# Four graph layers on one core: the transposes of a group's rows moved one group later, their staging one group further ahead

## What was changed

PE now does the products of group i, then the transposes of group i-2, then the tile that belongs to group i-1; the transposes of the last two groups follow behind the loop. ScalarE stages three groups ahead of its copy instead of two. The buffers (four for the staged `h`, four for the scans' results, four for the transposed rows, four PSUM banks for the products and two for the transposes), the loads, the stores and VectorE's order stay as they are.

```diff
-                for i in range(2):
+                for i in range(3):
                     stage_list(i)
                 for i in range(NGR):
                     n = z * NGR + i
-                    if i + 2 < NGR:
-                        stage_list(i + 2)
+                    if i + 3 < NGR:
+                        stage_list(i + 3)
                     act.wait_ge(group_T, n + 1)
...
                 for i in range(NGR):
                     group_gather(z, i)
+                    if i >= 2:
+                        group_rows(z, i - 2)
                     if i:
-                        group_rows(z, i - 1)
                         if (i - 1) // IG < ZITEMS[z]:
                             item_tiles(ZFIRST[z] + (i - 1) // IG, TILES[(i - 1) % IG])
-                group_rows(z, NGR - 1)
+                for i in range(NGR - 2, NGR):
+                    group_rows(z, i)
```

## The program it belongs to

```python
def _max_agg_conv(x, src, dst, W, b, n_nodes):
    h = jnp.einsum('nd,od->no', x, W) + b
    m = jax.ops.segment_max(h[src], dst, num_segments=n_nodes)
    return jnp.where(jnp.isneginf(m), 0.0, m)

for i in range(N_LAYERS - 1):
    x = _max_agg_conv(x, src, dst, Ws[i], bs[i], n)
    x = jax.nn.silu(x)
x = _max_agg_conv(x, src, dst, Ws[N_LAYERS - 1], bs[N_LAYERS - 1], n)
...
x = _layernorm(x + _L0_gnn_ref(x, edge_index, L0_gnn_Ws, L0_gnn_bs), axis=-1)
x = _layernorm(x + _L1_gnn_ref(x, edge_index, ...), axis=-1)
x = _layernorm(x + _L2_gnn_ref(node_type_100, x, edge_index, ...), axis=-1)
x = _layernorm(x + _L3_gnn_ref(x, edge_index, ...), axis=-1)
```

## Baseline

| | |
|---|---|
| time, median of 3 runs | 6802.99 us (6796.04 to 6825.17) |
| profiled execution, its own time | 6840.12 us |
| span of the profile | 6838.4 us |
| granted TensorE clock, mean | 0.751 |
| PE busy | 4061.4 us, 59% |
| VectorE busy | 4791.8 us, 70% |
| ScalarE busy | 3678.9 us, 54% |
| GpSimd busy | 4036.3 us, 59% |
| line 1146, PE, products | 1289.3 us busy, 4992 instructions |
| line 1158, PE, transposes | 568.4 us busy, 3328 instructions |
| line 1844, VectorE, scans | 1057.6 us busy, 828 instructions |

### Its profile

One profiled execution on the slowest core, in us unless ns is written; L12 is line 12 of the kernel. 1 busy time (PEld: TensorE's weight loads), 2 busy tenths in 40 slices (PEclk: granted clock), 3 DMA queues, 4 the chain that ended last, 5 costly groups with the idle time before them and its releaser, 6 DMA issues.

```text
span 6838.4 us, 72247 instructions
## 1 busy us (share of the span) xinstructions
PE 4061.4 (59%) x17778; PEld 2247.3 (33%) x17778; DVE 4791.8 (70%) x10492; ACT 3678.9 (54%) x5811; POOL 4036.3 (59%) x3913
## 2 busy tenths in 40 slices
PE   1276767657777887887886243343134333229798
PEld 1154444434444554554554011111111111114453
DVE  7887777777776876777777577777577777676612
ACT  0287878834544654554564566676266666315300
POOL 4377777735564764665667777777677777610000
PEclk6577777778988997998998555555555555559899
DMA  4266666658886886886886343444244444364265
GB/s 139 91 220 206 218 206 217 217 145 261 268 260 185 267 262 178 262 265 192 262 270 198 109 124 121 125 124 130 78 124 124 130 125 139 107 272 158 96 240 211
DMA packets 591532, 1252.19 MB, mean 183 GB/s; under 512 B 98658, under 2 KB 318552, under 8 KB 577682
## 3 DMA queue, kind: packets, MB, share of 16 engines
q1 hardware_dynamic: 452642, 929.31, 39.7%
q0 software_dynamic: 138480, 318.26, 17.3%
HBM read 732.89 MB, written 815.78 MB: 226 GB/s over the span
## 4 chain that ended last, share of the span: by engine, by line
POOL 38%; PE 24%; issue 15%; DVE 11%; DMA 8%; ACT 2%; SPq 1%; ACTq 0%; POOLq 0%; DVEq 0%; PEldq 0%
POOL GS L717 33%; PE PS L1146 10%; PE PS L1372 4%; PE PS L1158 4%; DMA GS<-srt_src 4%; POOL ad_e L717 3%; PE PS L1343 2%; PE PS L1348 2%; DMA vrow<-GS 2%; DVE xT L1844 2%; POOL R L717 2%; PE PS L1173 1%; DVE X L1400 1%; DVE xT L2162 1%; DVE GS L1400 1%
## 5 line engine op out<-in xcount | busy, mean ns | idle before, releaser
L717 POOL DMA_INDIRECT GS<-table,idx x2352 | 2414.0, 1026 | 870.1 <-issue 714.8
L1146 PE MATMUL PS<-GS 128*128 128x512 fp8e4 x4992 | 1289.3, 397 | 144.9 <-issue 92.9
L1844 DVE TENSOR_TENSOR_SCAN xT<-GS,xT,PS 128x512 f32<-128x512 bf16 x828 | 1057.6, 1277 | 383.0 <-PE PS L1146 377.6
L1173 PE MATMUL PS<-X,xT 128*128 128x512 bf16 x1616 | 558.9, 462 | 1032.2 <-DVE xT L1400 739.3
L923 ACT COPY GS<-PS 128x512 f32<-128x512 f32 x832 | 487.5, 586 | 762.6 <-PE PS L1158 736.3
L717 POOL DMA_INDIRECT ad_e<-vrow,Hx x600 | 647.1, 1078 | 319.2 <-issue 176.2
L717 POOL DMA_INDIRECT R<-vrow,Hx x600 | 626.4, 1044 | 353.0 <-DMA vrow<-GS 177.8
L909 ACT COPY GS<-GS 128x768 bf16 x832 | 691.3, 832 | 187.5 <-issue 117.4
L1146 PEld LDWEIGHTS PS<-GS 128*128 128x128 bf16 x4992 | 493.8, 102 | 670.5 <-issue 191.1
L897 ACT ACTIVATE X<-edges,key_col 128x800 bf16<-128x800 int16 x756 | 706.9, 948 | 3.5
L900 ACT ACTIVATE X<-X,small 128x800 bf16<-128x800 bf16 x756 | 705.2, 946 | 0.0
(11 more groups left out here) (446 smaller groups left out, 6521.9 us busy)
## 6 DMA issues: line engine op xcount, KB each, us to landing
adj<-aggT SPq DMA_DIRECT2D x209, 1600.0 KB
vrow<-GS SPq DMA_DIRECT2D x832, 256.0 KB
GS<-adj SPq DMA_DIRECT2D x100, 1600.0 KB, 7.3
runs<-GS SPq DMA_DIRECT2D x112, 952.0 KB
GS<-srt_keep SPq DMA_DIRECT2D x208, 512.0 KB, 5.8
GS<-hot_rows SPq DMA_DIRECT2D x156, 512.0 KB, 7.7
runs<-GS SPq DMA_DIRECT2D x112, 448.0 KB
runs_cf<-GS SPq DMA_DIRECT2D x112, 448.0 KB
```

The source lines that it names most:

```text
L717: gp.indirect_dma_start(out=dst, out_offset=None, in_=src, in_offset=bass.IndirectOffsetOnAxis(ap=ix, axis=0)).then_inc(s, 16)
L1146: ins = nc.tensor.matmul(PS[:, i % 4, :], h_stage[i % 4][:, (m * SPLIT + q) * D:(m * SPLIT + q + 1) * D], hot[i % 8][:, m * GR:(m + 1) * G ...
L1173: ins = nc.tensor.matmul(PS[:, bank + j, 0:n_col], lo_hot[:, t, :], keys[t][:, 512 * j:512 * j + n_col], start=(t == 0), stop=(t == GE - 1))
L1844: vec.tensor_tensor_scan(V_sb[b], keep_row[i % 8], PS[:, b, :], V_sb[(i - 1) % 4][:, GR - 1:GR] if i else -BIG, ALU.min, ALU.max).then_inc ...
```

## Measured

The kernel now needs 4.4% more time.

The changed kernel takes 7102.33 us (median of 4 runs, 7094.17 to 7118.56) where the kernel before takes 6810.63 us (median of 4 runs, the three given above and one more, 6796.04 to 6825.17): a ratio of 1.0443, 95% interval 1.0403 to 1.0483. It is slower by 292 us.

A forecast was written before the change was run, and what follows sets the result against it. It took the kernel to run in step with its quad loads, 8.4 us per quad. A loop of 10.4 us, half counted, adds 155 us over three passes, the first pass 10, to the kernel before: 6965 us, range 6870 to 7070.

The forecast's parts named there:

- The step that said the load is just in time: Third list pass: PE waits 0.47 us for the next quad, whose load took about 7.1 us; the period is 8.4 us.
- The step that closed the loop: SyncE's late store: second load issued 3.3 us after G(4Q)'s start (products of group 4Q), was 1.3; with 7.1 to landing, 10.4 us per quad.
- its range: An idler PE may be granted a lower clock; not priced, only left within the range of 6870 to 7070 us.
- The step that took half: Three list passes: other waits hide part of the 2.0 us longer loop, so 1.0 us over 156 quads, 155 us.
- The step on the first list pass: First list pass: the late store comes level with the second scan, adding 0.2 us to 52 quads, 10 us.
- The other side: Strongest rival: loads land sooner, late store costs nothing, PE spared half of 61 us scan waits per pass; about 6710 us; faster: 0.07.

## Looking back

### Why the direction was right and the size was wrong

**The cause.** The change makes the kernel 292 us slower (7102.33 us against 6810.63) because SyncE issues the load of each quad, that is, of the one-hot columns of four groups, behind a store of transposed rows in one stream, and the change makes those rows one group later. In the quads read one by one the load is therefore issued 3.4 us after the quad's first products instead of 1.3, and PE waits for it at the next quad: in 142 of 150 quads of the changed kernel the next products start within 0.15 us of the load's landing. Two runs show it from both sides. With PE's new order kept and only the load put ahead of the store the kernel took 6807.58 us, ratio 0.9972 (0.9952 to 0.9992) to the kernel before. With PE's old order and only the load put one store later it took 7247.93 us, and its last three list passes were 591, 602 and 602 us, where the changed kernel has 584, 587 and 575 and the kernel before 493, 498 and 486. ScalarE's half of the change, alone, gave a ratio of 1.0000 (0.9980 to 1.0021).

The Trainium skill, "Trainium Architecture — The Big Picture", section "Inside one NeuronCore", says that each engine has its own instruction stream and that engines meet only through semaphores. The trace agrees: no statement of SyncE was changed, and yet the time from the last scan that a load has to wait for to the issue of that load went from 0.31 to 5.01 us in the mean (150 quads). What is held back is the load that stands behind the store, which needs nothing of ScalarE's copy.

**The step that said the load is just in time: right for most quads.** It read one quad of the kernel before, where PE ran without a pause and then waited 0.47 us, with 7.1 us from the load's issue to its use. Over the last three passes the products started within 0.15 us of the landing in 104 of 150 quads.

**The step that closed the loop: right in its chain, too short in its length. This is the step that failed.** It said that the second load would be issued 3.3 us after a quad's first products and used 7.1 us later, a loop of 10.4 us per quad. The changed kernel has 3.87 and 7.48 us in the mean of 150 quads, a loop of 11.35 us. The 0.95 us that are missing come to 142 us over 150 quads, and the whole forecast of 6965 us missed by 137 (the other misses, of up to 30 us each, nearly cancel). 0.6 of the 0.95 us lie on the way to the issue. A quad with PE at its higher clock takes 3.41 us there, but behind a pause the next products are often slow: six of them took over 1.6 us in 48 of the 150 quads (2.08 us in one, instead of 1.46), and in these the way took 4.69 us, in the other 102 only 3.48. 0.4 us lie between the issue and the use: the forecast had them from one quad, and that quad was a quick one.

The granted clock over the last three passes fell from 0.97, 0.96 and 0.97 to 0.93, 0.92 and 0.94, of the levels 1.2 and 2.4 GHz. The Trainium skill, "TensorE: Matmul & The Clock Gate", section "What's actually happening", says that the engine's clock is throttled by default and that activity releases the throttle. By that the slow products belong behind a pause, and the trace agrees in part: the 48 slow ones stood behind 3.08 us of pause in the mean, the 102 others behind 1.85, but of the 98 pauses of over 2 us only 38 had slow products behind them. The forecast had left this to its range. An estimate from 3.87 less 3.48 us is 58 us over 150 quads. How much of the 292 us it really costs stays open: with six extra products ahead of each quad's wait the granted clock came back to 0.96 and 0.97 and the way to the issue shortened by 0.29 us, but the way from the issue to the use grew by 0.32, and the kernel took 7125.00 us, no less than 7102.33.

**The step that took half: near the right size, but not for its reason.** The forecast compared its loop of 10.4 us with a period of 8.4 us, read from one quad, and halved the difference of 2.0 to 1.0 us, since other waits, such as PE's waits for scans, would hide the rest. The mean period before was 9.56 us and not 8.4. So the loop of 10.4 us would have cost 0.84 us, and the half was close to that. Measured are 1.79 us, 11.35 less 9.56: the three passes went from 1476.5 to 1746.0 us, 269.5 us, where 155 were forecast. Without the halving the sum would have come to about 7125 us, near the 7102 measured, but by luck: the loop is 0.95 us too short and the period before 1.16 us too short. What made up for a part of the delay was this. The issue came 3.13 us later (3.87 against 0.74 in the mean, as many quads before had their load issued sooner than the one that was read). The load then landed 0.66 us sooner after its issue (7.36 us against 8.01), and PE used it 0.69 us sooner after its landing, as almost nothing else held it any more (0.12 us against 0.81). That leaves the 1.79 us.

**The step on the first list pass: right in its chain, wrong in its size.** There VectorE makes the one-hots from source numbers, and the forecast was that the late store comes level with the second scan that the load waits for and adds 0.2 us per quad, 10 us in all. The pass went from 594.4 to 628.6 us, 34 more. The quad's loads began 0.18 us after that scan's end in the mean before the change and 1.06 after it, so the store is not level with the scan. With the load ahead of the store this pass takes 571.7 us in the new order and 581.5 in the old. So the store cost 57 us in the changed kernel, and even before the change it held this pass back by 13.

**The other side.** The forecast named as its strongest rival that loads might land so much sooner that the late store cost nothing, and that PE would gain the scan waits it is spared, which would have given 6710 us. Loads did land sooner, by 0.66 us, against an issue that came 3.13 us later. The waits did go: 514.5 us ahead of the transposes became 43.7. The gain did not come. With the load ahead of the store, so that nothing else is in the way, the new order took 6807.58 us and the old 6798.86, ratios of 0.9972 and 0.9968 to the kernel before. PE gets to its next quad earlier and waits there: by the gaps between its matmuls 183 us went ahead of the transposes, and 122 came ahead of the products and 49 ahead of the tiles of edge counts. While the quads' loads are just in time, PE's lead over the scans is worth nothing that can be measured.

### What to carry to other kernels

Before an operation is moved to a later place on its engine, look at who waits for it and at what stands behind that wait in the waiter's own stream: here a load stood behind a store that it had nothing to do with, and the load had no slack. Put loads that something will soon need ahead of stores that nothing is waiting for, in the same stream. When a delayed step closes a loop, so that each load waits for the use of the one before it, price it as the loop's mean length less the mean period of before, with both means taken over many turns and the slow clock included. One good turn gave 8.4 us for the period before, where the mean was 9.56, and led to 10.4 us for the loop, where the mean was 11.35.

### What the runs showed of the hardware

PE's speed behind a pause was not steady: in the changed kernel six products of 512 columns took 1.46 us or, behind a pause of 2.82 us, 2.08 us; of 98 pauses of over 2 us, 38 had slow products (over 1.6 us) behind them and 60 had not. Six extra products ahead of each quad's wait raised the granted clock of a pass from about 0.93 to 0.96 and did nothing for the time. And the releaser that the profile names ahead of a wait on several semaphores need not be what it waited for last: in the changed kernel 1277 us ahead of the products (products and weight loads both counted) were put down to ScalarE's staging or to "issue", though in 142 of 150 quads the products started within 0.15 us of the load's landing; only with extra products between the two waits did the profile give 451.7 us to the load of the one-hot columns.
